# Loads of an adjacency matrix in pairs of blocks and in wider pieces, with x, the constants and the last steps laid out anew

**Trace summary.** How to read it: one execution, slowest core, us unless ns; L and a number is a source line. 1 busy time by engine, 2 the same in 40 slices (tenths; PEclk the granted TensorE clock), 3 DMA queues, 4 the chain that set the end, 5 groups by cost and what they waited for, 6 DMA issues and landing times.

```text
span 825.8 us, 11139 instructions
## 1 busy us (share of the span) xinstructions
PE 564.2 (68%) x4548; PEld 408.5 (49%) x4548; DVE 523.1 (63%) x576; ACT 143.9 (17%) x191; POOL 62.1 (8%) x62
## 2 busy tenths in 40 slices
PE   0414451627382949495858687979997999888983
PEld 0313341414262727383737474848685866545541
DVE  1593866262656879796989899989999920001103
ACT  2815562434332020202010000000000000000002
POOL 0111100000000000000010101010101030111200
PEclk9998566858595969696969797969998999999997
DMA  8999989999999999999999999999999999999994
GB/s 321 420 421 419 420 363 411 423 419 419 419 420 420 421 417 419 418 419 418 418 389 416 397 418 415 420 421 420 419 419 420 418 421 419 421 421 421 420 421 156
DMA packets 53713, 336.49 MB, mean 407 GB/s; under 512 B 6176, under 2 KB 8352, under 8 KB 18080
## 3 DMA queue, kind: packets, MB, share of 16 engines
q1 hardware_dynamic: 52896, 335.57, 98.6%
q10 hardware_dynamic: 768, 0.23, 0.1%
HBM read 333.68 MB, written 2.10 MB: 407 GB/s over the span
## 4 chain that ended last, share of the span: by engine, by line
DMA 32%; issue 28%; PE 22%; DVE 11%; ACT 3%; POOL 3%; ACTq 1%; POOLq 0%; DVEq 0%; SPq 0%
DMA tiles<-adjt_dram 31%; PE acc L486 19%; DVE racc L631 6%; ACT tiles L588 1%; DVE racc L644 1%; POOL rstd L435 1%; PE dps L496 1%; DMA bet<-beta_dram 1%; POOL dinv L439 1%; DVE racc L636 1%; DVE tiles L721 1%; PE dps L504 1%; DVE var L673 1%; PE acc L519 1%; ACT tiles L579 1%
## 5 line engine op out<-in xcount | busy, mean ns | idle before, releaser
L486 PE MATMUL acc<-tiles,y 128*64 128x256 f32 x4096 | 498.1, 402 | 66.3 <-DMA tiles<-adjt_dram 52.7
L486 PEld LDWEIGHTS acc<-tiles,y 128*64 128x64 f32 x4096 | 347.2, 145 | 196.2 <-DMA tiles<-adjt_dram 70.4
L631 DVE TENSOR_TENSOR racc<-tiles,racc 128x1024 f32<-128x1024 f32 x300 | 353.5, 1226 | 39.7 <-DMA tiles<-adjt_dram 29.2
L588 ACT ACTIVATE tiles<-tiles 128x2048 f32<-128x2048 f32 (+3 forms) x72 | 113.2, 1574 | 230.1 <-DMA tiles<-adj_dram 230.0
L496 PE MATMUL dps<-cst,racc 128*128 128x1 f32 x128 | 26.8, 330 | 122.0 <-DVE racc L644 122.0
L496 PEld LDWEIGHTS dps<-cst,racc 128*128 128x128 f32 x128 | 25.4, 295 | 130.3 <-DVE racc L644 128.0
L693 DVE TENSOR_TENSOR tiles<-acc,racc 128x256 f32<-128x256 f32 x16 | 6.7, 416 | 112.0 <-PE acc L486 112.0
L631 DVE TENSOR_TENSOR racc<-tiles 128x1024 f32<-128x1024 f32 x32 | 38.4, 1235 | 56.9 <-DMA tiles<-adjt_dram 53.4
L439 POOL TENSOR_TENSOR dinv<-deg,power 128x4 f32<-128x4 f32 x16 | 20.6, 1286 | 544.3 <-DVE deg L653 356.7
L644 DVE TENSOR_TENSOR racc<-racc,tiles 128x512 f32<-128x512 f32 x64 | 44.3, 692 | 3.2
L594 ACT ACTIVATE deg<-dps,cst 128x4 f32<-128x4 f32 x5 | 1.3, 264 | 242.8 <-PE dps L496 242.8
(11 more groups left out here) (38 smaller groups left out, 149.1 us busy)
## 6 DMA issues: line engine op xcount, KB each, us to landing
tiles<-adjt_dram SPq DMA_DIRECT2D x240, 1024.0 KB, 17.9
tiles<-adj_dram SPq DMA_DIRECT2D x43, 1024.0 KB, 18.6
tiles<-adjt_dram SPq DMA_DIRECT2D x32, 512.0 KB, 14.9
tiles<-adj_dram SPq DMA_DIRECT2D x20, 768.0 KB, 16.6
tiles<-x_dram SPq DMA_DIRECT2D x1, 2048.0 KB, 10.7
tiles<-xt_dram SPq DMA_DIRECT2D x2, 1024.0 KB, 26.4
out_dram<-tiles SPq DMA_DIRECT2D x8, 256.0 KB, 2.1
cst<-consts_dram ACTq DMA_DIRECT2D x1, 160.0 KB, 4.5
```

What stands on the lines that cost most here:

```text
L486: mm = nc.tensor.matmul(row[F * h:F * (h + 1), :], y[:, RB * u["c"] + k, :], tile(ld)[:, k, HALF * h:HALF * (h + 1)], start=opens and k == ...
L588: last = nc.scalar.activation(piece(ld)[:, r], piece(ld)[:, r], ACT.Copy, accum_out=farpart[:, g % 2, k + r, at:at + 1])
L631: nc.vector.tensor_tensor(part, tile(ld)[:, 2 * a:2 * a + 2], other[:, 2 * a:2 * a + 2], ALU.add).then_inc(summed, 1)
```

**Timings so far.**

- median of 3 runs: 830.08 us (828.98 to 831.28)
- profiled execution: 828.0 us, span 825.8 us
- DMA: 336.49 MB in 53713 packets, mean 407 GB/s; 6176 packets under 512 B
- TensorE matmuls busy: 564.2 us, 68%
- VectorE busy: 523.1 us, 63%
- ScalarE busy: 143.9 us, 17%
- GpSimd busy: 62.1 us, 8%
- chain that ended last, by engine: DMA 32%, issue 28%, PE 22%, DVE 11%

**Reference program.**

```python
def reference(x, adj, W, b, gamma, beta):
    h = jnp.maximum(_layernorm(x, axis=-1), 0.0)
    # with A = adj:
    A = adj.at[idx, idx].add(1.0)
    d = jax.lax.rsqrt(A.sum(axis=1))
    A_hat = d[:, None] * A * d[None, :]
    out = A_hat @ (h @ W + b)
    mean, var = out.mean(axis=0), out.var(axis=0)
    out = (out - mean) * jax.lax.rsqrt(var + 1e-5) * gamma + beta
    return x + jax.nn.leaky_relu(out, negative_slope=0.01)
```

**Modification.**

- Second reading: two neighbouring blocks of a row, starting at an even column, are fetched by one 2 MiB load into two adjacent slots. `adjt` is laid out so that a partition's share of such a pair is one run of 16 KB. The last block stays single.
- First reading: in rows 0 to 3 a far piece may be up to eight blocks wide instead of four, and then takes two adjacent slots. Block 0 of a row is moved to just ahead of block 1.
- `make_plan` looks for adjacent slots and has other constants and rules: for example, TensorE takes the degrees before a product when they are about to be ready.
- `x` is stored so that a partition's share is one run of 16 KB. W, b, gamma and beta come with the constants in one load. Prologue chunks start every three steps instead of four.
- Closing: the statistics of the first 15 rows are combined ahead of time, and the affine step, the addition and the stores go in six pieces (one, one, two, two, one, one chunks); the output is stored with partitions outermost.

```diff
 HALF = TS // 2
 SLOTS = 24
 HELD = 19
+WIDE_FAR = range(4)
+LEAD = 2
 BANKS = 7
 RESTART_BANK = {0: 0, 1: 6}
 EVAC_AT = (8, 6)
 XT_AT = 2
 CH = G // 2
+PACE = 3
+TAIL = [(0, 1), (1, 1), (2, 2), (4, 2), (6, 1), (7, 1)]
 CB = N // P // CH
 X_SLOTS, SCRATCH_SLOT = (SLOTS - 3, SLOTS - 2), SLOTS - 1
 LN_EPS = 1e-5
...
-    cuts = -(-n // RB)
+    cuts = -(-n // (2 * RB if g in WIDE_FAR else RB))
     widths = [n // cuts + (i < n % cuts) for i in range(cuts)]
     return [(k, 1, TS * (first + sum(widths[:i])), TS * widths[i], i) for k in range(RB) for i in range(cuts)]
...
-    lower, far = list(range(g)), far_pieces(g)
-    lead, far = far[:2], far[2:]
-    n = len(lower) + len(far)
-    at = {-(-(i + 1) * n // g) - 1: c for i, c in enumerate(lower)}
+    far = far_pieces(g)
+    lower = [[c] for c in range(g)]
+    if g == G - 1:
+        lower, rest = lower[:-1], lower[-1]
+    lead, far = far[:LEAD], far[LEAD:]
+    m, n = len(lower), len(lower) + len(far)
+    at = {-(-(i + 1) * n // m) - 1: cs for i, cs in enumerate(lower)}
     order = lead + [at[t] if t in at else far.pop(0) for t in range(n)]
-    order += [g] + list(range(g + 1, g + BAND[g] + 1))
+    if g >= 2:
+        order.remove([0])
+        order.insert(order.index([1]), [0])
+    order += [[c] for c in range(g, g + BAND[g] + 1)]
     if g == G - 1:
-        order[-2:] = [g, g - 1]
+        order += [[c] for c in rest]
     return order
...
+        ld = dict(n=len(steps), kind=kind, g=g, c=c, summed=None, far=None, product=None, split=None,
+                  mate=None, second=False, size=1)
         steps.append(dict(n=len(steps), kind=kind, g=g, c=c, t=t, load=ld, block=0, deg=None, closes_row=False))
         return steps[-1]
...
+                if isinstance(c, tuple):
+                    step = new_step("far", g, None, t)
+                    fars += 1
+                    step["load"]["piece"], step["load"]["far"] = c, fars
+                    step["load"]["size"] = 2 if c[1] * c[3] > RB * TS else 1
+                    continue
...
+                if c != cs[0]:
+                    steps[-2]["load"]["mate"], step["load"]["second"] = step["load"], True
                 nth += 1
...
+                steps[first_step]["deg"] = g - 1
             step["fars"] = fars
     again = [(g, c) for g in AGAIN_ROWS for c in range(g + BAND[g] + 1, G)]
     again[XT_AT:XT_AT] = [None, None]
     half = 0
     for t, gc in enumerate(again):
+        paired = 0 < t < len(again) - 1 and gc is not None and gc[1] % 2 == 1 and again[t - 1] == (gc[0], gc[1] - 1)
         step = new_step("again" if gc else "xt", *(gc or (None, None)), t)
...
+        if paired:
+            steps[-2]["load"]["mate"], step["load"]["second"] = step["load"], True
         if t == 0:
...
-LOAD, TURN, ADD, FOLD, PIECE, PRODUCT, DEGREE, SCALE = 2.49, 2.0, 2.4, 2.0, 2.2, 1.97, 1.3, 3.0
+LOAD, TURN, ADD, CLOSE, FOLD, PIECE = 2.49, 2.6, 2.42, 2.95, 2.0, 2.1
+PRODUCT, COLD, DEGREE, SCALE = 1.97, 3.5, 1.6, 2.6
 def make_plan(steps):
     products, pe_order = [], []
     free_at = {s: 0.0 for s in range(SLOTS)}
     for s in (*X_SLOTS, SCRATCH_SLOT):
-        free_at[s] = 100.0
-    occupant = {}
+        free_at[s] = 80.0
+    occupant, fresh = {}, {}
     waiting, y_at, begun = [], {}, set()
...
             return False
-        start = max(best[0], now["pe"])
-        degs = [u for u in waiting if u["kind"] == "deg" and u["ready"](start) is not None and u["ready"](start) <= start]
-        u = degs[0] if degs else best[2]
+        start, u = max(best[0], now["pe"]), best[2]
+        for d in waiting:
+            if d["kind"] == "deg" and d["ready"]() < start + PRODUCT:
+                start, u = max(start, d["ready"]()), d
         waiting.remove(u)
         pe_order.append(u)
         if u["kind"] == "deg":
             now["pe"] = start + DEGREE
             y_at[u["g"]] = now["pe"] + SCALE
+            if far_pieces(u["g"]):
+                now["dve"] = max(now["dve"], now["pe"] + 0.3)
         else:
             begun.add(row_of(u))
-            now["pe"] = start + PRODUCT
...
             ld = u["load"]
+            ld["multiplied"] = now["pe"]
             free_at[ld["slot"]] = max(now["pe"], ld["sum_end"])
         return True
...
         waiting.append(u)
+    def best_slots(count):
+        spans = [range(s, s + count) for s in free_at if all(s + d in free_at for d in range(count))]
+        def cost(span):
+            ready = max(free_at[s] for s in span)
+            around = [free_at.get(s, float("inf")) for s in (span[0] - 1, span[-1] + 1)]
+            return max(ready, now["load"] - TURN), -sum(a == float("inf") for a in around), span[0]
+        return min(spans, key=cost)
...
-        while min(free_at.values()) > now["load"] - 2 * LOAD and pe_step(min(free_at.values())):
-            pass
-        while min(free_at.values()) == float("inf"):
-            assert pe_step(float("inf")), ld
-        s = min(free_at, key=lambda q: (free_at[q], q))
-        ld["slot"], ld["before"] = s, occupant.get(s)
-        ld["nth"] = 1 if ld["before"] is None else ld["before"]["nth"] + 1
-        occupant[s] = ld
-        size = 1.0
+        if not ld["second"]:
+            count = 2 if ld["mate"] is not None else ld["size"]
+            def ready_at():
+                return max(free_at[s] for s in best_slots(count))
+            while ready_at() > now["load"] - 2 * LOAD and pe_step(ready_at()):
+                pass
+            while ready_at() == float("inf"):
+                assert pe_step(float("inf")), ld
+            span = best_slots(count)
+            ld["sem"] = span[0]
+            ld["before"] = [occupant[s] for s in span if s in occupant]
+            fresh[span[0]] = fresh.get(span[0], 0) + 1
+            nth = fresh[span[0]]
+            ld["after_x"] = any(s >= X_SLOTS[0] and s not in occupant for s in span)
+            size = count
+            if step["kind"] == "far":
+                size = ld["piece"][1] * ld["piece"][3] / (RB * TS)
+            begin = max(now["load"], max(free_at[s] for s in span) + TURN)
+            now["load"] = begin + LOAD * size
+            for s, d in zip(span, [ld, ld["mate"] or ld]):
+                occupant[s] = d
+                free_at[s] = float("inf")
+            for d, s in ((ld, span[0]), (ld["mate"], span[-1])):
+                if d is not None:
+                    d.update(slot=s, sem=span[0], nth=nth, land=now["load"] + 0.3, span=span, share=size)
+            while pe_step(ld["land"] - PRODUCT):
+                pass
         if step["kind"] == "far":
-            size = ld["piece"][1] * ld["piece"][3] / (RB * TS)
-        begin = max(now["load"], free_at[s] + TURN)
-        now["load"] = begin + LOAD * size
-        ld["land"] = now["load"] + 0.3
-        while pe_step(ld["land"] - PRODUCT):
-            pass
-        free_at[s] = float("inf")
-        if step["kind"] == "far":
-            now["act"] = max(now["act"], ld["land"]) + PIECE * size
-            free_at[s] = now["act"]
+            now["act"] = max(now["act"], ld["land"]) + PIECE * ld["share"]
+            for s in ld["span"]:
+                free_at[s] = now["act"]
...
             if step["block"] > 1:
-                now["dve"] = max(now["dve"], ld["land"]) + ADD
+                while step["g"] >= 1 and step["g"] - 1 not in y_at:
+                    assert pe_step(float("inf"))
+                now["dve"] = max(now["dve"], ld["land"]) + (CLOSE if step["closes_row"] else ADD)
                 if step["block"] == 2:
-                    step["with"]["sum_end"] = now["dve"]
-            ld["sum_end"] = now["dve"]
+                    first = step["with"]
+                    first["sum_end"] = now["dve"]
+                    if "multiplied" in first:
+                        free_at[first["slot"]] = max(first["multiplied"], now["dve"])
+            ld["sum_end"] = now["dve"] if step["block"] > 1 else float("inf")
             enqueue_product(ld, False)
...
         y = sb("y", [P, NB, F])
         racc = sb("racc", [P, RB, TS])
         zsave = sb("zsave", [P, TS])
-        cst = sb("cst", [P, 2 * P + F])
-        ident, swap, ones = cst[:, 0:P], cst[:, P:2 * P], cst[:, 2 * P:2 * P + F]
-        w2 = sb("w2", [P, 2 * F])
-        bias = sb("bias", [P, F])
-        gam, bet = sb("gam", [P, 1]), sb("bet", [P, 1])
+        cst = sb("cst", [P, 4 * P + 2])
+        ident, swap, w2 = cst[:, 0:P], cst[:, P:2 * P], cst[:, 2 * P:3 * P]
+        ones, bias = cst[:, 3 * P:3 * P + F], cst[:, 3 * P + F:4 * P]
+        gam, bet = cst[:, 4 * P:4 * P + 1], cst[:, 4 * P + 1:4 * P + 2]
         deg = sb("deg", [P, G, RB])
         farpart = sb("farpart", [P, 2, RB, 3])
         farsum = sb("farsum", [P, 2, RB])
         dinv = sb("dinv", [P, G, RB])
         power = sb("power", [P, CB])
         mean, var, rstd = sb("mean", [P, CB]), sb("var", [P, CB]), sb("rstd", [P, CB])
-        stats = sb("stats", [P, 2, G, 6])
+        stats = sb("stats", [P, 12 * G + 3])
```

(89 more changed lines are left out.)

**After the run.** The kernel now needs 6.0% more time.

The changed kernel takes 878.63 us (874.95 to 882.79, six runs) against 829.92 us for the kernel before in the same session: a ratio of 1.0595, with a 95% interval of 1.0577 to 1.0613. It is slower by 48.7 us. The span of the profiled execution went from 825.8 to 872.8 us, by 47.0 us.

A forecast was written before the change was run, and what follows sets the result against it. The kernel was taken as bound by its loads almost from end to end, with bytes unchanged. Gains of 2.3 (start), 3.2 (middle) and 1.1 us (end) summed to 6.6 us, so 823.5 us, with a range of 818 to 830.

The forecast's parts named there:

- counts more closely: Load plan: a closer count was one of the reasons given for taking back 3.2 of 5.8 us in slow slices.
- the middle: Slices 6, 7, 21 and 23, at 363 to 411 GB/s, loads held back by their slots: 3.2 of 5.8 us regained.
- the start: First 12 us, which carried 2.99 MB where 420 GB/s would carry 5.04: long runs take back 2.3 of 4.9 us.
- the shorter prologue frees the slots of x earlier: Prologue: earlier release of x's slots, one reason for the 3.2 us; wide pieces needing adjacent slots may cost part.
- runs of 16 KB bring no rate: Steady loads: no gain seen, since mixed 6 and 8 KB runs and 8 KB alone move the same 420 GB/s.
- pairs neither help nor hurt: Second reading: TensorE has slack there, so pairs were given no gain and no loss.
- The end: After the last load: aggregation from 1.02 to about 0.2 us, six pieces save about 0.3 of 5.53: 1.1 us.
- The way to the other side: Rows 2 and 3: wide pieces lack adjacent slots, queue idles 2 to 3 us in each of four rows: 834 us; slower 0.11.

**Why the prediction was wrong.**

**The main cause is how the plan now picks a slot.** Of all slots that its model has free 2.6 us before the next load is due, it takes the packed, lowest one, and not the one that has been free longest. The model can err by far more than 2.6 us (one piece was expected to be summed at 55 us and was summed at 76), and a load whose slot is not free stops the whole in-order queue: behind that piece it stood for 39.5 us. With the longest-free slot put back, and nothing else, the changed kernel took 831.4 us instead of 878.6. The kernel before with the new rule alone took 919.0 instead of 828.4. With loads of one slot only but the new rule it took 883.6, and 826.3 with the old rule. With the margin raised to 12 us, 840.2.

**That the plan "counts more closely" and that, with degrees and the slots of `x` ready sooner, 3.2 us come back in the middle** (four slices between 103 and 475 us, where the kernel before moved 363 to 411 GB/s) was the step that failed. The diff shows the new cost of a slot, and the prediction read it as one that looks for neighbours; its first element, which throws away how long a slot has been free, was not worked through. The stretch from 60 to 120 us lost 22.8 us instead, and that from 200 to 400 us 14.7. Even with the old rule (and single loads) the middle gained nothing: 405 GB/s from 60 to 120 us as before, 417 from 200 to 400 us where it was 419, and the slices that begin at 83, 124 and 454 us still show 374, 392 and 366 GB/s. That kernel took 826.3 against 828.4 us, no more than the start below accounts for.

**That the shorter prologue frees the slots of x earlier** holds only with narrow pieces. The prologue is counted in steps, and a wide piece is one step of twice the bytes. The last rows of the prologue's result were written at 107.8 us before, at 95.7 us with loads of one slot, and at 115.2 us in the changed kernel (111.2 with the longest-free slot); the plan has those slots free at 80. In the kernel with wide pieces and the longest-free slot, a load waits 24.1 us for them and 2 GB/s flow from 105 to 110 us. Leaving the wide pieces out brought 831.4 down to 825.1 us. That the wait for the slots of x is all of that difference was read from the trace and not tried by itself.

**That runs of 16 KB bring no rate, and pairs neither help nor hurt** was wrong by a little. Runs of 6 and 8 KB both move 420 GB/s, and it was concluded that longer ones would too. Pairs move 426 to 428, worth about 2 us once the slot rule is out of the way. A pair has twice the run and is also one load of twice the size; which of the two brings the rate was not tried apart.

**The start was right.** Forecast were 2.3 us from long runs of x and one load of constants. The first 12 us carried 4.00 MB instead of 2.99, which is 2.4 us at 421 GB/s. How this divides between the two was not tried.

**The end was mis-sized:** forecast were 1.1 us from a shorter aggregation and from six pieces instead of eight; from the end of the last product to the end of the span it was 13.1 us before and is 13.0 now. The aggregation fell from 1.02 to 0.22 us as forecast, and from the first addition's start to the last one's end it is 5.29 us instead of 5.53, also as forecast, but from the affine step's start to the end of the span it is now 9.6 us where it was 9.0. This is the timeline of the changed kernel's end (start, us, instruction):

```profile
861.51 0.22 DVE L773 BATCH_NORM_AGGREGATE mv<-stats 128x2 f32<-128x15 f32 x1
...
863.16 5.19 ACT L665 ACTIVATE tiles<-tiles,fin 128x512 f32<-128x512 f32 x6 [4.63 <-DVE fin L778]
864.11 1.30 DVE L784 TENSOR_TENSOR tiles<-tiles 128x512 f32<-128x512 f32 x2 [0.98 <-ACT tiles L665]
864.83 5.20 SPq L494 DMA_DIRECT2D out_dram<-tiles  x6
865.84 3.56 DVE L784 TENSOR_TENSOR tiles<-tiles 128x1024 f32<-128x1024 f32 x4 [0.44 <-ACT tiles L665]
```

The six stores are all issued 6.9 us after the affine step begins (864.83 + 5.20 - 863.16), and the eight of before were too, at 6.8 (818.49 + 5.17 - 816.82). What is left after the last issue grew from 2.1 to 2.8 us: a store of 256 KB now lands 2.6 us after its issue instead of 2.1. Whether its rows, now 16 KB apart in the output, are the reason was not tried.

**The way to the other side that was named,** a queue idle behind wide pieces that find no adjacent slots, for 834 us, had the right victim, the in-order queue, and the wrong culprit. No search for neighbours was needed: with loads of one slot and the new rule the kernel took 883.6 us.

**What to carry to other kernels.**

Where a plan made ahead of time assigns buffers to an in-order load queue, let it take the buffer that has been free longest; "free just in time" by a model puts each of the model's errors on the path, and with loads of one slot 8 loads of distance instead of 17 cost 7% here (883.6 against 826.3 us). If buffers must be adjacent, make adjacency the tie-break among the oldest, not the other way round. Before timing such a plan, print the distance from each buffer's last use to its next load, and compare the median time from issue to landing with the kernel before: 9.3 us against 17.9 stands on the first page. Medians are not enough, though: with the 12 us margin and with the longest-free slot the distance is 11 loads and the time to landing 14.8 and 14.9 us, and yet the times are 840.2 and 831.4 us. The longest wait of the queue for a slot is 37.3 us in the first and 24.1 in the second, so look at the longest waits too. And what is paced in steps changes its pace when a step changes its size.

**What the runs showed that was not expected.**

- The steady rate rises with 2 MiB pairs in runs of 16 KB over 1 MiB loads in runs of 8 KB: 426 to 428 GB/s instead of 420 to 421, in the same stretch of two kernels that differ in nothing else. The Trainium skill, page "DMA: Bandwidth & Descriptors", in the section on bandwidth, puts a ceiling of 435.2 GB/s on the 16 ports into on-chip memory. The runs here stay below it.
- The granted clock of TensorE was lower in the changed kernel, in stretches that lost rate and behind them: 0.63 instead of 0.66 from 60 to 120 us, 0.65 instead of 0.72 from 120 to 200, 0.92 instead of 1.00 from 660 to 780. How far slower products draw out the loads' waits for them was not tried.
- The engines' work hardly changed where 47 us of span were lost: VectorE was busy for 523.3 us (523.1 before), TensorE for 571.6 (564.2), ScalarE for 140.3 (143.9). It is enough that the loads ask for their results earlier.
